# Copying all cache pages inside the linear layers instead of leaving a quarter of them to the attention

## What was changed

All 128 pages are copied in the first block: pages 0 to 63 on SyncE's queue, pages 64 to 127 on GpSimd's. The copies in periods 1 to 4 of the attention, their semaphores and the two waits of the key loads are gone (`range(1, 0)` would be empty anyway). `EARLY` becomes 128, so SyncE's part grows from 40 to 64 pages and GpSimd's from 56 to 64.

```diff
-LATE = 2
+LATE = 0
 EARLY = (B - LATE) * NPP
-GATHER_SP = 40
+GATHER_SP = 64
...
-        sent = {n: sem(f"sent_{n}") for n in ("x_half0", "x_half1", "mask", "pages_late0", "pages_late1",
-                                              "pages_sp", "pages_pool")}
+        sent = {n: sem(f"sent_{n}") for n in ("x_half0", "x_half1", "mask", "pages_sp", "pages_pool")}
...
             def k_load(u):
                 if there(u):
-                    if u == 6:
-                        sp.wait_ge(sent["pages_late0"], 16 * NPP)
-                    if u == 7:
-                        sp.wait_ge(sent["pages_late1"], 16 * NPP)
                     wait(sp, "k_lo", u)
...
                 w_load(j - 1)
-                if 1 <= j <= 2 * LATE:
-                    for n in range(NPP // 2):
-                        copy_page(sp, EARLY + (j - 1) * (NPP // 2) + n, page_ids, pages, kv_batch)\
-                            .then_inc(sent[f"pages_late{(j - 1) // 2}"], 16)
                 store(j - (UNITS - B + 2))
```

## The computation

```python
x = x + lora_linear(x, ids0)                 # [8, 128, 512]
x = x + lora_linear(x, ids1)
x = x + quantised_linear(x, codebook)
q, k, v = rope(rmsnorm(x @ Wq.T)), rope(rmsnorm(x @ Wk.T)), x @ Wv.T
kc = k_cache[block_table].reshape(8, 512, 8, 128)
vc = v_cache[block_table].reshape(8, 512, 8, 128)
k_all, v_all = concat(kc, k), concat(vc, v)  # 640 keys
valid = (arange(512) < cache_seqlens) for the cached keys, all true for the new ones
probs = softmax(where(valid, q @ k_all.T / sqrt(128), -1e30))
x = x + (probs @ v_all) @ Wo.T
```

## Where the time went without the edit

| what | before |
|---|---|
| median of 3 runs | 1394.49 us |
| the profiled execution | 1399.51 us, span 1397.8 us |
| busy PE, DVE, ACT, POOL | 1226.6, 974.8, 840.2, 562.2 us |
| page copies issued by SyncE's queue, by GpSimd's | 72, 56 |
| granted TensorE clock, 166 to 194 us | 0.50 |
| PE busy, 166 to 194 us | 0.00 us |
| DMA share and rate, 153 to 177 us | 0.97 to 0.98, 296 to 318 GB/s |

### Its profile

One profiled execution on the slowest core, in us unless ns is written; L12 is line 12 of the kernel. 1 busy time (PEld: TensorE's weight loads), 2 busy tenths in 40 slices (PEclk: granted clock), 3 DMA queues, 4 the chain that ended last, 5 costly groups with the idle time before them and its releaser, 6 DMA issues.

```text
span 1397.8 us, 22734 instructions
## 1 busy us (share of the span) xinstructions
PE 1226.6 (88%) x6848; PEld 1053.1 (75%) x6848; DVE 974.8 (70%) x2042; ACT 840.2 (60%) x2233; POOL 562.2 (40%) x688
## 2 busy tenths in 40 slices
PE   4986427999999999999999999999999999996886
PEld 2865326878888888888888888888888888885775
DVE  3879325667777777777777777777777777775565
ACT  3121226666776676777776777777767777664453
POOL 3932243434444444444444444444444444432130
PEclk9998758999999999999999999999999999998899
DMA  7576825753433333333333333333333333323211
GB/s 223 155 257 221 260 54 143 193 151 95 95 95 95 95 95 95 95 94 95 92 91 93 95 94 94 89 94 94 94 91 86 91 91 91 92 75 82 55 46 38
DMA packets 211352, 152.88 MB, mean 109 GB/s; under 512 B 139357, under 2 KB 180334, under 8 KB 209190
## 3 DMA queue, kind: packets, MB, share of 16 engines
q1 hardware_dynamic: 208902, 136.36, 36.8%
q0 software_dynamic: 2080, 14.87, 3.4%
q10 hardware_dynamic: 256, 0.26, 0.1%
HBM read 145.15 MB, written 39.86 MB: 132 GB/s over the span
## 4 chain that ended last, share of the span: by engine, by line
PE 50%; DMA 22%; issue 7%; POOL 2%; SPq 2%; DVE 2%; ACT 0%; DVEq 0%; POOLq 0%; ACTq 0%
DMA x_unit<-x_parts 22%; PE pq L1053 5%; PE sc L1055 5%; PE sc L1053 5%; PE sc L1054 5%; PE pt L1119 4%; PE pq L1054 4%; PE pq L1055 4%; PE po L1053 2%; PE po L1055 2%; PE po L1054 2%; PE pkv L1053 2%; PE pkv L1054 2%; PE pkv L1055 2%; SPq L740 1%
## 5 line engine op out<-in xcount | busy, mean ns | idle before, releaser
L905 POOL TENSOR_TENSOR w_first<-w_first 128x512 f32<-128x512 f32 x64 | 82.3, 1286 | 457.9 <-DVE w_first L1203 457.9
L1178 DVE TENSOR_TENSOR pl<-pt,ph 128x512 fp32r<-128x512 f32 x320 | 217.7, 680 | 6.5 <-ACT ph L938 6.5
L938 ACT ACTIVATE ph<-pt 128x512 fp32r<-128x512 f32 x320 | 189.6, 593 | 42.8 <-PE py L1055 28.9
L1257 DVE SCALAR_TENSOR_TENSOR acc<-po,inv_total,acc 128x512 f32<-128x512 f32 x256 | 191.2, 747 | 31.3 <-PE po L1055 24.7
L1053 PE MATMUL pq<-w_split,x_unit 128*128 128x512 f32 x256 | 109.7, 428 | 109.9 <-DMA x_unit<-x_parts 73.6
L1187 DVE CUSTOM_DVE_ANT_0 w_first<-sc,mask_u 128x640 f32<-128x640 f32 x128 | 105.5, 824 | 112.8 <-PE sc L1055 109.4
L1187 DVE CUSTOM_DVE_ANT_0 probs<-sc,mask_u 128x640 f32<-128x640 f32 x128 | 105.5, 824 | 104.8 <-PE sc L1055 101.3
L922 POOL TENSOR_TENSOR w_split<-w_raw_u,w_split 128x640 fp32r<-128x640 f32 x56 | 87.8, 1569 | 210.1 <-ACT w_split L938 210.1
L1053 PE MATMUL sc<-kh,qh 128*128 128x320 f32 x512 | 166.1, 324 | 3.8 <-DVE mx L1187 3.8
L1054 PE MATMUL sc<-kl,qh 128*128 128x320 f32 x512 | 160.8, 314 | 0.0
L1055 PE MATMUL sc<-kh,ql 128*128 128x320 f32 x512 | 160.6, 314 | 0.0
(11 more groups left out here) (174 smaller groups left out, 3324.2 us busy)
## 6 DMA issues: line engine op xcount, KB each, us to landing
x_unit<-x_parts SPq DMA_DIRECT2D x64, 512.0 KB, 5.3
kv_batch<-in_pages SPq DMA_DIRECT2D x72, 256.0 KB, 3.3
w_raw_u<-in_w_units SPq DMA_DIRECT2D x56, 320.0 KB, 2.9
mask_u<-mask_rows SPq DMA_DIRECT2D x64, 256.0 KB, 4.5
k_raw<-kv_batch SPq DMA_DIRECT2D x64, 256.0 KB, 6.1
v_raw<-kv_batch SPq DMA_DIRECT2D x64, 256.0 KB, 6.6
kv_batch<-in_pages POOLq DMA_DIRECT2D x56, 256.0 KB, 3.6
x_parts<-parts SPq DMA_DIRECT2D x8, 512.0 KB, 7.3
```

The source lines that it names most:

```text
L905: pool.tensor_tensor(qr[:, :, :], q1[:, :, :], q2[:, :, :], ALU.add).then_inc(S["q_roped"], 1)
L938: return act.activation(dst, src, ACT.Copy, **kw)
L1178: return dve.tensor_tensor(dst, src, hi, ALU.subtract)
L1257: dve.scalar_tensor_tensor(out=acc[:, u % B, :], in0=po[:, :], scalar=inv_total[:, u % 2, h:h + 1], in1=acc[:, u % B, :], op0=ALU.mult, op ...
```

## Measured

Run time went up by 0.58%.

The changed kernel took a median of 1398.95 us (20 runs, 1393.92 to 1409.69) against 1392.19 us before (20 runs, 1387.21 to 1403.09). The ratio is 1.0058, with a 95% interval of 1.0032 to 1.0084: slower by 0.58%, or about 8.1 us. The profiled execution took 1407.21 us, with a span of 1405.4 us, 7.6 us over the span before.

What follows compares the result with a forecast made beforehand. Bound first by GpSimd at the end of the linear layers, then by the pace of the attention's units. 13.6 us added minus 6.5 us given back is 7.1 us slower: 1394.5 + 7.1 = 1401.6 us, range 1397 to 1408 us.

Steps and rivals of the forecast that it cites:

- GpSimd sets the start of the attention, and a page costs it 1.70 us, so 8 pages add 13.6 us: End of the linear layers: everybody waits for GpSimd, whose 8 more pages at 1.70 us each add 13.6 us.
- SyncE's 24 pages fill time in which it waited: Linear layers: SyncE's 24 more pages end at 135.5 us, its loads at 146.0, before the store at 152.94; adds nothing.
- The attention gets 6.5 us back from the 32 copies that no longer stand in it: Attention, units 2 to 7: without the 32 late pages they get back 5.8 us by unit paces, taken as 6.5 us.
- Early units somewhat faster than later ones: Attention's first periods: less to compute, so they could come out somewhat below 17.85 us; estimate 6.5 instead of 5.8 us.
- The way to the other side: Early attention periods run at 16 us, giving back 15 against 13.6 us, about 1393 us; faster by over 0.3%: chance 0.05.

## Looking back

### Why the prediction was right

I forecast 1401.6 us from a start of 1394.5 us, 7.1 us slower, in a range of 1397 to 1408 us. Measured were 1398.95 us against 1392.19 us, 6.8 us between the medians and 8.1 us by the ratio of 1.0058 (1.0032 to 1.0084). The forecast of 1401.6 us lies 2.6 us above the median, mostly because the kernel before came out 2.3 us under the 1394.5 us that I started from. The main cause is the eight pages that GpSimd copies in addition before the border of the two blocks, where all engines wait for it: with them the attention's start moved by 13.65 us, and the attention got 6.5 us of that back because the 32 copies in it were gone. The interval reaches from about 4.5 to 11.7 us, so that the sum meets the measured difference to about 1 us is partly luck.

- **GpSimd sets the start of the attention, and a page costs it 1.70 us, so 8 pages add 13.6 us.** Right. The attention started at 207.79 us in place of 194.14 us, 13.65 us later, while TensorE was idle for 49 us. That this meets 13.6 us to a tenth is luck: GpSimd needed only 12.77 us more for its pages, because those beside the store of x_parts took 2.3 us each in place of 2.5 us, and 0.9 us came from a later first page and from the work and the border behind the last one. With all 128 pages still copied in the linear layers but only 56 of them on GpSimd, the kernel took 1385.68 us, ratio 0.9954 (0.9928 to 0.9980), and the attention started at 190.05 us. With eight pages moved from SyncE to GpSimd in the kernel before and nothing else changed, it took 1403.57 us, ratio 1.0087 (1.0044 to 1.0130), and the attention started 14.9 us later, counted from GpSimd's first page. Both signs follow GpSimd's pages and not the bytes.
- **SyncE's 24 pages fill time in which it waited.** Right. Its pages ended at 136.2 us (forecast 135.5), its weight and mask loads at 145.0 us (146.0), and the store that follows started at 153.14 us against 152.94 us. Even with 72 pages on SyncE, where that store slipped to 159.76 us, the attention started early.
- **The attention gets 6.5 us back from the 32 copies that no longer stand in it (the late copies).** Right in size. From the load of unit 2 to that of unit 7 it took 95.02 us before and 88.52 us after, 6.5 us less. Of this 3.5 us are shorter waits of TensorE for x, and 3.0 us are its matmuls, 81.36 us in place of 84.33 us, with a granted clock of 0.93 over the stretch before and 0.96 after. With the late copies left out and the linear layers unchanged the kernel took 1385.28 us, ratio 0.9954 (0.9923 to 0.9985), about 6.4 us less.
- **Early units somewhat faster than later ones, because they have less to compute.** This small reason was not borne out. I took it for the 0.7 us between my 6.5 us and the 5.8 us by which the paces of early and later units differed before the change. The first two of the five did have less, 80 and 95 matmuls against about 102, but they took 17.84 us, with a granted clock of 0.81, and 17.48 us. After the change the early units took 88.52 / 5 = 17.70 us and those behind them 70.57 / 4 = 17.64 us. The four later ones had themselves been 0.2 us slower each before, which nothing here explains; that 6.5 us was met to a tenth is luck as well.
- **The way to the other side**, early units of 16 us that give back 15 us, was not taken: no profiled execution had the five under 17.5 us on average.

What holds up the attention is mostly the late copies' bytes, as far as the traces show it. Cut to 16 KB each, but still 9.6 us of SyncE's queue for eight, the late copies left five units at 89.6 us, against 95.0 us with full ones and 87.9 us without any. That kernel's time, 1390.18 us (ratio 0.9978, 0.9951 to 1.0005), does not decide it.

In the kernel before, pages of GpSimd that took 1.70 us each took 2.53 us while SyncE's store of x_parts ran. The Trainium skill, "DMA: Bandwidth & Descriptors", section "SWDGE vs HWDGE vs iDMA", says that each DMA engine goes round robin between its internal queues, with the copies of GpSimd and those of SyncE in different ones. No run here shows the engines' inner order.

### What to carry to other kernels

Work moved ahead of a border where all engines meet was free here only on an engine that was not the last to arrive. SyncE took 24 or 32 more pages without delaying the attention, and 8 more on GpSimd moved its start by 13.65 us. So find who arrives last, read what one item costs it, and split by that: the same 128 copies gave 0.46% with 72 on SyncE and cost 0.58% with 64.

### What the runs showed of the hardware that was not expected

A late and an early beginning. GpSimd reached its first page at 76.2 to 76.8 us in three profiled executions (before, after, and all pages in the linear layers with 72 on SyncE) and at 67.2 to 67.6 us in the other three. The trace after the change, one of the late ones, shows a stretch in it, where GpSimd's operation on 128x8 elements stands beside VectorE's:

```profile
52.19 2.87 POOL L288 CAST lens_f<-lens_i 128x8 f32<-128x8 int32 x1
52.53 2.48 DVE L555 TENSOR_TENSOR parts<-xt,parts 128x512 fp32r<-128x512 f32 x4
...
55.42 5.70 POOL L290 TENSOR_SCALAR pos<-lens_f,tok_f 128x8 f32<-128x8 f32 x1
55.53 0.67 DVE L555 TENSOR_TENSOR bl<-acc,bh 128x512 fp32r<-128x512 f32 x1
56.13 0.99 DVE L611 TENSOR_SCALAR chosen<-acc,thr,cb 128x512 f32<-128x512 f32 x2
57.05 1.28 DVE L621 TENSOR_TENSOR chosen<-chosen 128x512 f32<-128x512 f32 x2
58.25 2.06 DVE L616 SCALAR_TENSOR_TENSOR chosen<-acc,thr,chosen 128x512 f32<-128x512 f32 x3
60.24 0.67 DVE L621 TENSOR_TENSOR chosen<-chosen 128x512 f32<-128x512 f32 x1
60.95 0.75 DVE L616 SCALAR_TENSOR_TENSOR chosen<-acc,thr,chosen 128x512 f32<-128x512 f32 x1
```

and the same operation in the kernel without late copies, one of the early ones:

```profile
50.08 2.71 DVE L597 SCALAR_TENSOR_TENSOR xt<-po,bias,xt 128x512 f32<-128x512 f32 x4
...
51.55 0.33 POOL L290 TENSOR_SCALAR pos<-lens_f,tok_f 128x8 f32<-128x8 f32 x1
...
52.71 3.48 DVE L555 TENSOR_TENSOR parts<-xt,parts 128x512 fp32r<-128x512 f32 x4
53.09 0.95 POOL L293 TENSOR_SCALAR w_raw<-w_raw 128x512 f32<-128x512 f32 x1
```

The operation took 5.70 us beside VectorE operations whose operands all lie in SBUF, and 0.33 us beside one that reads an operand from PSUM. The Trainium skill, "GPSIMD Engine Reference", section "1. Specifications", says that GpSimd's access to SBUF is shared with VectorE and contends with VectorE's operations that have two SBUF inputs; the traces agree, with 5.70 against 0.33 us. It is not always GpSimd that pays: in the early beginning its operation at 53.09 us kept its 0.95 us, and VectorE's four subtractions into `parts` took 3.48 us in place of the 2.48 us of the late one. The step is as large as the effect under study, so starts were compared from GpSimd's first page where the executions differed in it. What makes an execution begin one way or the other was not tried. The 20 runs after the change fall into two groups, 11 from 1393.92 to 1399.01 us and 9 from 1406.39 to 1409.69 us, and the profiled one, with the late beginning, is in the upper group; that the beginning makes up this spread is argued, not shown.

A copy held an issuing engine for different times. On SyncE it was 109.71 / 64 = 1.71 us in the linear layers, where the copies are issued from a loop (`eng.Fori`), and 9.61 / 8 = 1.20 us in the attention, where they are written out one by one, whether it moved 256 or 16 KB (the first eight took 1.28 us each). Whether the loop or the length of the series makes the difference was not tried. On GpSimd it was 1.70 us, unless another large transfer ran.

The border of the two blocks, from GpSimd's last work to its first in the attention, took 6.30 us in both executions with 64 pages on GpSimd and 5.65 us in the other four. Why was not tried.
